# A graph network stack: the next trip's input rows split on the row side and transposed by two DMAs

### What does this kernel compute?

```python
def reference(x, adj, ...):
    x = _layernorm(x + attention_block(x, adj))        # 8 heads, x @ w_qkv, masked softmax, projection, inner LN
    x = _layernorm(x + gated_graph_block(x, adj))      # 3 recurrent steps: z, r, hv from adj @ h and h
    x = _layernorm(x + graph_attention_block(x, adj))  # x @ W, pairwise scores, softmax, elu
    x = _layernorm(x + relation_block(x, adj))         # adj.T * (q k^T), row norm, times v
    return x

# the part of the attention block that the change feeds
qkv = (x @ w_qkv).reshape(b, n, 3, H, hd).transpose(2, 0, 3, 1, 4)
q, k, v = (qkv[0], qkv[1], qkv[2])
...
o = o @ w_proj + b_proj
...
return o + ln
```

### What was edited?

The next trip's rows are no longer transposed by TensorE. ScalarE copies x_in to a new tile x16_hi (float16, the same rows, the 128x128 blocks in the order of the transposed tile), GpSimd subtracts to get x16_lo, and two transposing DMAs carry them to xT_hi and xT_lo. The stage x_split takes the place of x_transpose and stands between norm1 and f2_transpose instead of between elu and norm2. Its DMAs wait for the last mix of the running trip, which reads the probabilities in the xT tiles. The queries wait for both DMAs. Fold no longer waits for the transpose of the next rows. GpSimd's addition to x_in waits for the two splits. The load of the next rows moves from behind norm1 to behind rescale; it still waits for the reading of x_in in the projection. All five strings of TURNS are new.

```diff
--- before.py
+++ after.py
@@ -28,83 +28,82 @@
 
 STAGES = [
     ("keys", 0), ("values", 0), ("scores", 0), ("scores", 1),
-    ("mix", 0), ("mix", 1), ("o_transpose", 0), ("project", 0), ("inner_norm", 0), ("rescale", 0),
+    ("mix", 0), ("mix", 1), ("o_transpose", 0), ("project", 0), ("inner_norm", 0), ("rescale", 0), ("load_next", 0),
     ("norm0", 0), ("state_transpose", 0), ("state_part", 0), ("neighbours", 0), ("state_low", 0), ("reset_gate", 0),
     ("value_sums", 0), ("reset_parts", 0), ("update_gate", 0), ("new_value", 0), ("blend", 0), ("state_parts", 0),
     ("state_rows", 0), ("state_part", 1), ("neighbours", 1), ("state_low", 1), ("reset_gate", 1), ("value_sums", 1), ("reset_parts", 1),
     ("update_gate", 1), ("new_value", 1), ("blend", 1), ("state_parts", 1), ("state_rows", 1), ("state_part", 2),
     ("neighbours", 2), ("state_low", 2), ("reset_gate", 2), ("value_sums", 2), ("reset_parts", 2), ("update_gate", 2), ("new_value", 2),
-    ("blend", 2), ("state_parts", 2), ("state_rows", 2), ("norm1", 0), ("load_next", 0), ("f2_transpose", 0),
-    ("features", 0), ("edges", 0), ("edge_exp", 0), ("edge_transpose", 0), ("edge_mix", 0), ("elu", 0), ("x_transpose", 0), ("norm2", 0),
+    ("blend", 2), ("state_parts", 2), ("state_rows", 2), ("norm1", 0), ("x_split", 0), ("f2_transpose", 0),
+    ("features", 0), ("edges", 0), ("edge_exp", 0), ("edge_transpose", 0), ("edge_mix", 0), ("elu", 0), ("norm2", 0),
     ("f3_transpose", 0), ("fold", 0), ("relate", 0), ("squares", 0), ("relation_mix", 0), ("queries", 0), ("norm3", 0)]
-AHEAD = ("x_transpose", "queries")
+AHEAD = ("x_split", "queries")
 
 TURNS = {
     "PE":
...
     "DVE":
...
     "ACT":
...
     "POOL":
...
     "SP":
...
 }
 
 
@@ -245,6 +244,8 @@
 
 
         x_in = per_group("x_in", [P, GR, D], F32)
+        x16_hi = per_group("x16_hi", [P, KC, GR, P], F16)
+        x16_lo = per_group("x16_lo", [P, KC, GR, P], F16)
         xT_hi = per_group("xT_hi", [P, KC, COLS], F16)
         xT_lo = per_group("xT_lo", [P, KC, COLS], F16)
         fT_hi = per_group("fT_hi", [P, KC, COLS], F16)
@@ -323,6 +324,10 @@
         k_hi, k_lo = ([chunked(t) for t in part] for part in (k_hi_flat, k_lo_flat))
         h16_hi = [as_rows(t) for t in q_hi]
         h16_lo = [as_rows(t) for t in q_lo]
+
+        def blocks_of(t):
+            return t.rearrange("p i (c d) -> p c i d", c=KC)
+
         g_hi = [as_rows(t) for t in aT_hi]
         g_lo = [as_rows(t) for t in aT_lo]
         edge = [t[:, 0, :].rearrange("p (i n) -> p i n", n=N) for t in rh]
@@ -358,13 +363,15 @@
         x_loads = Rises(ctx, nc, "x_loads", ["x_loaded"] * 16)
         stores = Rises(ctx, nc, "stores", ["out_stored"] * 16)
         p_turns = [[Rises(ctx, nc, f"p_turns_{i}{b}", ["p_turned"] * 32) for b in range(2)] for i in range(GR)]
-        x_bank = Rises(ctx, nc, "x_bank", ["xT_ps", "q_ps"])
-        x_by_scalar = Rises(ctx, nc, "x_by_scalar", ["xT_hid", "q_hid"])
-        x_by_vector = Rises(ctx, nc, "x_by_vector", ["xT_lod", "q_lod"])
-        x_by_pool = Rises(ctx, nc, "x_by_pool", ["xb_done"])
-        xT_ps, q_ps = x_bank.kind("xT_ps"), x_bank.kind("q_ps")
-        xT_hid, q_hid = x_by_scalar.kind("xT_hid"), x_by_scalar.kind("q_hid")
-        xT_lod, q_lod = x_by_vector.kind("xT_lod"), x_by_vector.kind("q_lod")
+        x_bank = Rises(ctx, nc, "x_bank", ["q_ps"])
+        x_by_scalar = Rises(ctx, nc, "x_by_scalar", ["x16_hid", "q_hid"])
+        x_by_vector = Rises(ctx, nc, "x_by_vector", ["q_lod"])
+        x_by_pool = Rises(ctx, nc, "x_by_pool", ["x16_lod", "xb_done"])
+        q_ps = x_bank.kind("q_ps")
+        x16_hid, q_hid = x_by_scalar.kind("x16_hid"), x_by_scalar.kind("q_hid")
+        x16_lod, q_lod = x_by_pool.kind("x16_lod"), x_by_vector.kind("q_lod")
+        x_turns = Rises(ctx, nc, "x_turns", ["x_turned"] * 32)
+        x_turned = x_turns.kind("x_turned")
         x_loaded = x_loads.kind("x_loaded")
         out_stored = stores.kind("out_stored")
 
@@ -502,6 +509,18 @@
                     sp.dma_start_transpose(pT_lo[g][i][b], p16_lo[g][i][:, 4 * b:4 * b + 4, :].rearrange("p s n -> p (s n)")) \
                         .then_inc(p_turned[i][b][g], 16)
 
+            def x_split(g, trip, _n):
+
+                sp.wait_ge(x16_hid[g], x16_hid.at(g, trip, 1))
+                if trip > 0:
+                    sp.wait_ge(pv_ps[g], pv_ps.at(g, trip - 1, GR))
+                sp.dma_start_transpose(xT_hi[g][:, :, :].rearrange("p c (i n) -> p (c i) n", i=GR),
+                                       x16_hi[g][:, :, :, :].rearrange("p c i d -> p (c i d)")).then_inc(x_turned[g], 16)
+                yield
+                sp.wait_ge(x16_lod[g], x16_lod.at(g, trip, 1))
+                sp.dma_start_transpose(xT_lo[g][:, :, :].rearrange("p c (i n) -> p (c i) n", i=GR),
+                                       x16_lo[g][:, :, :, :].rearrange("p c i d -> p (c i d)")).then_inc(x_turned[g], 16)
+
             def load_next(g, trip, _n):
 
                 if trip == TRIPS - 1:
@@ -521,7 +540,7 @@
                 sp.dma_start(dst, src).then_inc(ld_rows, 16)
             for g in GROUPS:
                 load(g, 0)
-            program(TURNS["SP"], {"scores": scores, "load_next": load_next, "norm3": norm3})
+            program(TURNS["SP"], {"x_split": x_split, "scores": scores, "load_next": load_next, "norm3": norm3})
             for g in GROUPS:
                 sp.wait_ge(out_stored[g], out_stored.at(g, TRIPS, 0))
 
@@ -541,9 +560,13 @@
 
             pool.wait_ge(ident_made, 6 + 2 * len(GROUPS))
 
-            def x_transpose(g, trip, _n):
-
-                pool.wait_ge(xT_ps[g], xT_ps.at(g, trip, 1))
+            def x_split(g, trip, _n):
+
+                pool.wait_ge(x16_hid[g], x16_hid.at(g, trip, 1))
+                nc.gpsimd.tensor_tensor(x16_lo[g][:, :, :, :], blocks_of(x_in[g][:, :, :]), x16_hi[g][:, :, :, :],
+                                        ALU.subtract).then_inc(x16_lod[g], 1)
+                yield
+                pool.wait_ge(x16_lod[g], x16_lod.at(g, trip, 1))
                 nc.gpsimd.tensor_tensor(x_in[g][:, :, :], x_in[g][:, :, :],
                                         shift_row[:, :].unsqueeze(1).to_broadcast([P, GR, D]), ALU.add) \
                     .then_inc(xb_done[g], 1)
@@ -609,7 +632,7 @@
                 nc.gpsimd.tensor_tensor(rel_norm[g][:, :], sq_sum[g][:, :], neg_half[:, :], ALU.pow) \
                     .then_inc(rn_done[g], 1)
 
-            program(TURNS["POOL"], {"x_transpose": x_transpose, "scores": scores, "inner_norm": inner_norm,
+            program(TURNS["POOL"], {"x_split": x_split, "scores": scores, "inner_norm": inner_norm,
                            "norm0": rsqrt_of(AFTER0), "state_transpose": state_transpose, "reset_parts": reset_parts,
                            "state_parts": state_parts, "norm1": rsqrt_of(AFTER1), "norm2": rsqrt_of(AFTER2), "squares": squares,
                            "norm3": rsqrt_of(AFTER3)})
@@ -671,17 +694,8 @@
                                 lambda k: fT_lo[g][:, k, i * P:(i + 1) * P], w_hi, w_lo, start, True, True)
 
 
-            def x_transpose(g, trip, _n):
-
-                pe.wait_ge(x_loaded[g], x_loaded.at(g, trip, 16))
-                if trip > 0:
-                    pe.wait_ge(resid_done[g], resid_done.at(g, trip - 1, 2))
-                for i in range(GR):
-                    last = turned_rows(g, 0, x_in[g], i)
-                last.then_inc(xT_ps[g], 1)
-
             def queries(g, trip, _n):
-                pe.wait_ge(xT_lod[g], xT_lod.at(g, trip, 1))
+                pe.wait_ge(x_turned[g], x_turned.at(g, trip, 32))
                 if trip > 0:
                     pe.wait_ge(ss_done[g], ss_done.at(g, trip - 1, 1))
                 with_high(g, 0, qkv_part(qkv_hi, 0), qkv_part(qkv_lo, 0), xT_hi[g])
@@ -917,8 +931,6 @@
 
             def fold(g, trip, _n):
 
-                if trip < TRIPS - 1:
-                    pe.wait_ge(xT_lod[g], xT_lod.at(g, trip + 1, 1))
                 pe.wait_ge(t_hi[g], t_hi.at(g, trip, 4))
                 with_high(g, 0, gate_part(wt_hi, WM), gate_part(wt_lo, WM), fT_hi[g])
                 yield
@@ -972,7 +984,7 @@
             nc.tensor.transpose(ps[:, 7, 0:P], adj_sb[:, :], ident[:, :]).then_inc(prep_pe, 1)
             pe.wait_ge(prep_done, 1)
 
-            program(TURNS["PE"], {"x_transpose": x_transpose, "queries": queries, "keys": keys, "values": values,
+            program(TURNS["PE"], {"queries": queries, "keys": keys, "values": values,
                          "scores": scores, "mix": mix, "o_transpose": o_transpose,
                          "project": project, "state_transpose": state_transpose, "state_part": state_part, "state_low": state_low,
                          "neighbours": neighbours, "reset_gate": reset_gate, "value_sums": value_sums,
@@ -1003,9 +1015,12 @@
                 return step
 
 
-            def x_transpose(g, trip, _n):
-                act.wait_ge(xT_ps[g], xT_ps.at(g, trip, 1))
```

(82 more changed lines are left out.)

### What did one profiled run look like?

How to read it: one execution, slowest core, us unless ns; L and a number is a source line. 1 busy time by engine, 2 the same in 40 slices (tenths; PEclk the granted TensorE clock), 3 DMA queues, 4 the chain that set the end, 5 groups by cost and what they waited for, 6 DMA issues and landing times.

```text
span 1460.3 us, 35488 instructions
## 1 busy us (share of the span) xinstructions
PE 1363.2 (93%) x14113; PEld 1149.6 (79%) x14113; DVE 1125.6 (77%) x2635; ACT 1101.9 (75%) x2613; POOL 679.2 (47%) x1042
## 2 busy tenths in 40 slices
PE   3999999999989999999979999999989999999985
PEld 3679877898778886888868987789867898688863
DVE  4576789787887778787887877978788777878774
ACT  3766788877877778777877867887788777878763
POOL 0454355544465435553455534554436543555332
PEclk9889999999999999999999999999999999999996
DMA  5330022300233003210142102130032300321000
GB/s 164 62 70 9 1 52 48 70 2 15 41 66 63 1 9 66 59 38 1 34 70 53 23 1 59 41 69 10 9 52 62 63 9 9 59 53 30 1 8 22
DMA packets 162166, 57.56 MB, mean 39 GB/s; under 512 B 142160, under 2 KB 160848, under 8 KB 162000
## 3 DMA queue, kind: packets, MB, share of 16 engines
q1 hardware_dynamic: 162000, 55.29, 18.0%
HBM read 13.31 MB, written 8.39 MB: 15 GB/s over the span
## 4 chain that ended last, share of the span: by engine, by line
PE 76%; DVE 9%; ACT 6%; DMA 4%; SPq 2%; POOL 2%; issue 1%; ACTq 0%; DVEq 0%; POOLq 0%
PE ps L650 30%; PE ps L658 15%; PE ps L624 5%; PE ps L641 4%; PE ps L725 3%; PE ps L809 3%; PE ps L845 3%; DMA fT_lo<-p_more 2%; PE ps L741 2%; PE ps L762 2%; ACT gates L1036 2%; PE ps L713 1%; PE ps L892 1%; PE ps L933 1%; DVE neg_max L1282 1%
## 5 line engine op out<-in xcount | busy, mean ns | idle before, releaser
L650 PE MATMUL ps<-aT_hi,wt_hi 128*128 128x256 f16 x1152 | 267.1, 273 | 0.0
L650 PE MATMUL ps<-aT_hi,wt_lo 128*128 128x256 f16 x1152 | 266.9, 273 | 0.0
L584 POOL TENSOR_TENSOR rh_lo<-state,rh_hi 128x512 f16<-128x512 f32 x96 | 111.8, 1164 | 193.4 <-ACT rh_hi L1067 193.1
L658 PE MATMUL ps<-aT_lo,wt_hi 128*128 128x256 f16 x1152 | 172.6, 273 | 0.0
L1036 ACT ACTIVATE gates<-ps,neg_max 128x128 f32<-128x128 f32 x512 | 146.2, 379 | 13.6 <-DVE neg_max L1282 12.8
L556 POOL TENSOR_TENSOR state<-gates,state 128x512 f16<-128x512 f32 x64 | 76.1, 1190 | 109.5 <-ACT state L1041 109.4
L1247 DVE BATCH_NORM_STATS2 stats<-resid 128x6 f32<-128x256 f32 x320 | 120.5, 419 | 5.5
L650 PEld LDWEIGHTS ps<-aT_hi,wt_hi 128*128 128x128 f16 x1152 | 112.6, 98 | 14.3
L579 POOL TENSOR_TENSOR fT_lo<-state,fT_hi 128x512 f16<-128x512 f32 x64 | 75.6, 1181 | 102.6 <-ACT fT_hi L1086 102.6
L650 PEld LDWEIGHTS ps<-aT_hi,wt_lo 128*128 128x128 f16 x1152 | 112.7, 98 | 12.8
L658 PEld LDWEIGHTS ps<-aT_lo,wt_hi 128*128 128x128 f16 x1152 | 111.7, 98 | 13.8 <-DVE aT_lo L1323 0.2
(11 more groups left out here) (226 smaller groups left out, 4466.4 us busy)
## 6 DMA issues: line engine op xcount, KB each, us to landing
x_in<-in_x_dram SPq DMA_DIRECT2D x32, 256.0 KB, 3.0
out_dram<-gates SPq DMA_DIRECT2D x32, 256.0 KB, 2.3
gates<-in_L_gnn_w_w_dram SPq DMA_DIRECT2D x3, 512.0 KB, 4.5
state<-in_L_gnn_u_w_dram SPq DMA_DIRECT2D x2, 256.0 KB, 6.2
aT_hi<-state SPq DMA_TRANSPOSE x32, 2.4
aT_lo<-state SPq DMA_TRANSPOSE x32, 2.5
rh_hi<-state SPq DMA_TRANSPOSE x32, 2.5
rh_lo<-state SPq DMA_TRANSPOSE x32, 2.5
```

Of the source, the lines that this page charges most:

```text
L584: nc.gpsimd.tensor_tensor(rh_lo[g][:, :, :], rh[g], rh_hi[g][:, :, :], ALU.subtract) \
L650: nc.tensor.matmul(chunked(bank(g, b))[:, c, :], w(k, c), f_hi[:, k, :], start=start and c == 0 and k == 0 and n == 0, stop=False, skip_gr ...
L658: last = nc.tensor.matmul(chunked(bank(g, b))[:, c, :], w_hi(k, c), f_lo[:, k, :], start=False, stop=stop and k == KC - 1, skip_group_chec ...
```

### How fast was the old version?

| what | value |
|---|---|
| time, median of 3 runs | 1464.36 us (1464.09 to 1467.17) |
| profiled execution, its own time / its span | 1462.06 us / 1460.3 us |
| granted TensorE clock, mean | 0.972 |
| TensorE matmul busy | 1363.2 us, 93% |
| TensorE weight load busy | 1149.6 us, 79% |
| VectorE busy | 1125.6 us, 77% |
| ScalarE busy | 1101.9 us, 75% |
| GpSimd busy | 679.2 us, 47% |
| share of the chain that ended last | TensorE 76%, VectorE 9%, ScalarE 6%, DMA 4%, GpSimd 2% |
| DMA queue of SyncE | 55.29 MB, 18.0% of 16 engines |

### Did it help?

Run time went down by 1.6%.

| | before | after |
|---|---|---|
| time, median | 1464.72 us (4 runs, 1464.09 to 1467.17) | 1441.8 us (4 runs, 1439.49 to 1444.2) |
| ratio to before | 1 | 0.9841, 95% interval 0.9819 to 0.9862 |
| span of the profiled execution | 1460.3 us | 1437.5 us |
| TensorE busy / span less busy | 1363.2 / 97.1 us | 1339.2 / 98.3 us |
| VectorE / ScalarE / GpSimd busy | 1125.6 / 1101.9 / 679.2 us | 1102.2 / 1092.5 / 716.6 us |

The change made the kernel 1.6% faster, 22.9 us. The page after shows the shape of it: the same shares, a TensorE that is as crowded as before, and a chain with less TensorE and more ScalarE in it.

The account below looks back on a forecast made before the run. The prediction took TensorE, busy 93% of the span, to bound the kernel. Its sum was -13 + 2 + 2 = -9 us, with another 3 us from TensorE's waits about -12 us: 1452 us, range 1440 to 1466.

Parts of the forecast that it names:

- Transposes in the trips: TensorE, 28 groups after the first trip: removing four transposes of 0.47 us each saves 13 us, all on the path.
- The start: First trip: queries start at an estimated 37.3, 2 us later, after ScalarE's and GpSimd's splits and the DMA; some 2 us more follow.
- The further 2 us: First trip: some 2 us more lost while the other groups' rows trickle in.
- VectorE's relief and the released bank: TensorE's waits: less VectorE work and a bank no longer held for the transpose take off another 3 us.
- The new orders: All engines: a risk that they fit the chip worse, with TensorE's idle time in the trips growing by 20 us.
- the way to the other side: Worse-fitting orders, crowded SyncE queue: TensorE idle 20 us more, giving 1472 us; chance of slower by over 0.2% was 0.15.
- SyncE's queue: SyncE, waiting in order with 64 more DMAs of 2.5 us: might hold up the transposes of the probabilities.
- GpSimd, said to gain 38 us of work and to have room: GpSimd, 47% busy: gains a split of 1.18 us each, 38 us in all, and has room for it.

### Why was the prediction right, and where its sum was short?

The forecast was 1452 us in a range of 1440 to 1466, faster with a chance of 0.77; measured were 1441.8 us, 22.9 us below the kernel before (ratio 0.9841, 0.9819 to 0.9862). The direction and the range held, the time only 2 us inside the lower end; the gain was nearly twice the 12 us of the forecast.

The main cause is the TensorE time of the transposes, and it counts because the new engine orders keep TensorE fed. With the 128 transposes put back as dead work in the kernel after, the time rose by 14 us (by the ratios 17). Between the two profiled executions, 17.8 us apart, 10 to 13 us of it came in the trips, where their columns are 28 x 0.47 = 13 us, and some 5 us came at the start, where the dead transposes wait for GpSimd as the old ones did not. The second cause is the new orders by themselves: with the old path they took 1454.3 us, 8.5 us below before. Against that kernel the new path lost 4 to 5 us at the start and won about 20 us in the trips, of which the columns are 13.

- **Transposes in the trips, forecast 13 us.** Right in size. The reason given, that TensorE bounds the kernel and all of it lies on the path, was wrong for the old orders. With the new path in the old orders, and GpSimd's new work behind norm2, TensorE was busy 15.2 us less and idle 17 us more, and the kernel took 1466.2 us, 0.3% more than before. It was 6.5 us late in the first trip and won only 3 us after that. A busy share of 93% did not tell that a column was on the path; only the new orders put it there. The Trainium skill, Perfetto Trace Analysis, section Identifying the Most-Contended Engine, says to optimize the engine of the highest occupancy first, and warns that TensorE's matmul busy share is no good measure of its headroom. This case agrees with the warning: the same work taken away was worth about 1% in one set of orders and nothing in the other.
- **The start, forecast +2 us and +2 us.** Right: the first queries began at 37.98 against a forecast of 37.3 and 35.16 before. The further 2 us, for the other groups' rows, show beside the kernel with the old path in the same new orders: at its four first reads of x_in in the projection the kernel after was 4.1 to 4.8 us late (one execution of each).
- **VectorE's relief and the released bank, forecast 3 us together.** Perhaps too small: with one dead VectorE operation of 0.68 us put into the kernel after for each group and trip (busy time up by 15.7 us, where the change had taken 23.4 away), the time rose by 5 us by the medians, 9 by the ratios. It stood in another place than the removed work, so its size there is no measure of the term. The bank alone was not tried.
- **The new orders, in the forecast only as a risk.** This is the step that was mis-sized: they were no term of the sum, with 1472 us as the way to the other side. With the old path they took 1454.3 us, 0.6% or 8.5 us below before, and over 1000 us of the trips TensorE was idle for 29.8 us in place of 38.6. Part of it can be read in the trace: before, GpSimd began norm2 of a group 1.6 us (median) after VectorE had its moments (mean and variance) ready, since the addition to x_in stood ahead of it; with the old path in the new orders 1.0 us. In the kernel after it is 0.1 us, as there the addition is no longer ahead of norm2, which comes with the new place of the split and was no term of the forecast either. The earlier load of the next rows changed with the orders and was not tried alone.
- **SyncE's queue, feared to hold up the transposes of the probabilities.** It did so by a little, and the new orders outweighed it. From 100 to 1350 us TensorE waited for such DMAs 18.2 us before and 24.2 us with the new path in the old orders (GpSimd's work behind norm2); in the new orders 7.6 us with the old path and 9.1 us with the new one. The new path has 64 more DMAs and a DMA share of 21.8% in place of 18.0%. The Trainium skill, DMA: Bandwidth & Descriptors, section DMA Transpose (X-bar), allows only types of two bytes; the change agrees, as the rows are split into float16 halves first, and no run tried a wider type.
- **GpSimd, said to gain 38 us of work and to have room.** True only for the place that the change gives it. With the same work directly ahead of norm2, in the old orders, the kernel took 1529.8 us, 4.7% more than before; moved behind norm2 it took 1466.2 us. One dead GpSimd operation of 1.16 us ahead of norm2 in the kernel before cost 1.5%, 21 us of its 37 us, with no other engine or DMA touched. So an engine that works for half of the span was on the path there, for over half of what was added. The rest of the 67 us goes with a second thing that stood ahead of norm2 in the first of these kernels, and that no run tried alone: GpSimd's wait for ScalarE's copy (46 us of idle time between the moments and norm2, against 15 us with the dead operation).

What the clock did: the granted clock, of its levels 1.2 and 2.4 GHz, averaged 0.82 of full from 35 to 100 us before and 0.89 from 38 to 100 us after, and 0.98 and 1.00 from there to 300 us. The forecast had no term for it. It is a small part of the gain: three executions of the kernel before with a mean of 0.971 took 1463.6 to 1466.7 us, and one of the kernel after with the same mean took 1444.2 us, so 19 to 22 us of the 22.9 remain at an equal mean clock. Over all executions the mean was 0.971 to 0.978 before and 0.971 to 0.980 after.

### What carries over to other kernels?

A busy share near the top does not say that work taken off that engine shortens the time: find in the trace whether its idle time is set by its order or by chains of others. Here the gain came only with orders made anew for the lighter load. When work moves to an engine with room, look first at what stands behind it there in the order; two operations of 2.4 us together, and the wait for their input, ahead of a chain of four tiny ones cost more than four times what the move could win. Price a removed cost by putting it back as dead work in the new kernel, look in the trace whether the dead work waits for something that the old work did not (here that added some 5 us), and cross path and order when a change holds both.

### What did the runs show of the hardware?

The dead GpSimd operation cost 21 us in 32 places, more than half of its own 1.16 us each, though GpSimd was busy for under half of the span. Such waits went with a lower clock: in the new path with the old orders and GpSimd ahead of norm2, TensorE had no transposes of x_in to do (15 us less work) and yet was busy 10.7 us longer than in the kernel before (1373.9 against 1363.2), at a mean granted clock of 0.959 to 0.960 in four executions against 0.971 to 0.978.
